# Group-norm moments taken in chunks inside the strips, and key projections moved beside the logits

**Profile.** The page is one execution under the profiler, slowest core; times in us unless marked ns, Lnnn a source line. Parts: engine busy times, 40 slices in busy tenths (PEclk is TensorE's granted clock), DMA queues, the critical chain, the costliest instruction groups (busy, mean ns, idle before and its releaser), DMA issues.

```text
span 5995.6 us, 296026 instructions
## 1 busy us (share of the span) xinstructions
PE 4951.6 (83%) x125589; PEld 3498.2 (58%) x125589; DVE 3670.1 (61%) x6377; ACT 2236.8 (37%) x4706; POOL 2198.1 (37%) x2548
## 2 busy tenths in 40 slices
PE   0058888888888888888888898888888888888887
PEld 0036666666666666666666666666666666666665
DVE  5736666566666666666655665666656666566665
ACT  0024433334344443344333343433333434334333
POOL 3123343333433334243343334333342433434343
PEclk9989999999999999999999999999999999999999
DMA  7845455444545445454454545544454544545444
GB/s 253 300 120 151 130 157 153 140 140 136 153 149 152 147 132 162 131 159 145 133 163 127 149 133 153 156 137 148 131 157 135 159 144 135 163 127 158 139 141 145
DMA packets 436687, 905.46 MB, mean 151 GB/s; under 512 B 67738, under 2 KB 277602, under 8 KB 435074
## 3 DMA queue, kind: packets, MB, share of 16 engines
q1 hardware_dynamic: 359458, 653.50, 36.3%
q0 software_dynamic: 75872, 232.37, 12.4%
HBM read 564.44 MB, written 321.20 MB: 148 GB/s over the span
## 4 chain that ended last, share of the span: by engine, by line
PE 57%; DVE 15%; issue 14%; DMA 7%; POOL 3%; ACT 2%; SPq 1%; DVEq 0%; POOLq 0%; ACTq 0%
PE pvb L690 14%; PE stb L672 8%; PE proj L590 7%; DVE rr L978 7%; PE proj L608 7%; PE proj L578 6%; PE mxb L651 6%; PE stb L665 5%; PE proj L560 4%; DVE nm L972 3%; DVE vt L884 3%; DMA qs<-q_mem 2%; DMA k_mem<-knat 2%; ACT qnat L788 1%; DMA bl<-b_mem 1%
## 5 line engine op out<-in xcount | busy, mean ns | idle before, releaser
L828 ACT ACTIVATE prob<-stb 128x512 f32<-128x512 f32 (+1 forms) x2496 | 1276.8, 562 | 1883.6 <-PE stb L672 1883.5
L972 DVE TENSOR_REDUCE nm<-mxb 128x2 f32<-128x448 f32 x2322 | 1350.9, 617 | 527.5 <-PE mxb L651 523.4
L512 POOL TENSOR_TENSOR ostage<-osc,ostage 128x256 f32<-128x256 f32 x576 | 415.9, 730 | 2635.0 <-DVE osc L982 2633.4
L690 PE MATMUL pvb<-prob,vt 128*32 128x64 f32 (+1 forms) x27648 | 1125.6, 247 | 80.2 <-issue 80.1
L690 PE MATMUL pvb<-prob,ones 128*32 128x64 f32 (+1 forms) x27648 | 1106.6, 244 | 78.3 <-issue 78.2
L978 DVE RECIPROCAL rr<-pvb 128x256 f32<-128x256 f32 x576 | 1008.0, 1750 | 139.5 <-PE pvb L690 136.4
L651 PE MATMUL mxb<-ks,qs 128*64 128x256 f16 x9288 | 778.2, 279 | 150.1 <-DVE nm L972 132.4
L690 PEld LDWEIGHTS pvb<-prob,vt 128*32 128x32 f32 x27648 | 714.4, 114 | 315.1 <-issue 312.6
L672 PE MATMUL stb<-qs,ks 128*64 128x128 f16 (+1 forms) x19968 | 806.0, 225 | 78.2 <-issue 78.0
L690 PEld LDWEIGHTS pvb<-prob,ones 128*32 128x32 f32 x27648 | 766.6, 113 | 92.9 <-issue 90.3
L672 PEld LDWEIGHTS stb<-qs,ks 128*64 128x64 f16 x19968 | 600.1, 114 | 368.2 <-issue 345.5
(11 more groups left out here) (68 smaller groups left out, 4030.8 us busy)
## 6 DMA issues: line engine op xcount, KB each, us to landing
ks<-k_mem SPq DMA_DIRECT2D x588, 208.0 KB, 3.5
qs<-q_mem SPq DMA_DIRECT2D x582, 192.0 KB, 5.0
k_mem<-knat SPq DMA_DIRECT2D x196, 416.0 KB, 3.1
ostage<-in_x POOLq DMA_DIRECT2D x392, 192.0 KB, 2.9
q_mem<-qnat SPq DMA_DIRECT2D x196, 384.0 KB, 2.8
b_mem<-qnat SPq DMA_DIRECT2D x194, 384.0 KB, 3.1
out_x<-ostage POOLq DMA_DIRECT2D x384, 192.0 KB, 5.5
qs<-in_x SPq DMA_DIRECT2D x64, 768.0 KB, 6.9
```

Source lines behind the costliest of these rows:

```text
L690: mm = nc.tensor.matmul(o, v, prob[:, g, h].rearrange("p r q -> p (r q)")[:, c0:c0 + n], start=(blk == m and m % 2 == 0 and g == 0 and kin ...
L828: nc.scalar.activation(prob[:, g, :, r0:r0 + n, :], stb[g][:].rearrange("p (h r q) -> p h r q", h=GH, r=2)[:, :, r0:r0 + n, :], ACT.Exp).t ...
L972: nc.vector.tensor_reduce(nm[:, m // 6, 2 * g:2 * g + 2, m % 6], windows, axis=AX.XY, op=ALU.max, negate=True).then_inc(max_done, 1)
```

**Starting point.**

| | before |
|---|---|
| median of 3 runs | 5992.26 us |
| profiled execution, its own time | 5997.18 us |
| its span | 5995.6 us |
| mean granted TensorE clock | 0.959 of full speed |
| TensorE matmul busy | 4951.6 us (83%) |
| TensorE weight load busy | 3498.2 us (58%) |
| VectorE busy | 3670.1 us (61%) |
| ScalarE busy | 2236.8 us (37%) |
| POOL busy | 2198.1 us (37%) |
| `reciprocal` of `window` (L978), VectorE | 1008.0 us, 576 instructions |
| `tensor_reduce` of `maxima` (L972), VectorE | 1350.9 us, 2322 instructions |

**Reference program.**

```python
# x: (8, 256, 96, 96) float32; 8 heads of 32, blocks of 8x8 queries, halo 3 -> windows of 14x14 keys
g = x.reshape(8, 32, 8, 96, 96)                     # group norm: 32 groups of 8 channels
v = ((g - g.mean((2, 3, 4))) / sqrt(g.var((2, 3, 4)) + 1e-5)).reshape(x.shape)
q = einsum('bchw,oc->bohw', v, q_weight)
kv = pad(einsum('bchw,oc->bohw', v, kv_weight), 3)  # zeros around
# per block: 64 queries against the 196 keys of its window
attn = softmax(q @ k.T * 32**-0.5 + rel_height + rel_width)
return x + attn @ v_                                # back in image layout
```

**Modification.**

- Only image 0's moments are taken before the first strip. Those of image b+1 are taken during image b: POOL loads chunks of 4 rows (`load_chunk`), three per strip in strips 0 to 7, and VectorE takes their moments at the end of steps 4, 8 and 12 (`chunk_moments`). In strip 8 they are aggregated (step 2), averaged over groups by two new tasks G (steps 3 and 6), and turned into scales (step 8), which POOL reads from `cur`. The chunk tile shares its place with the edge rows.
- The moments and weights of the opening have tiles and semaphores of their own. `ks`, `bl` and four of five slots of `xs` are no longer cleared. The tasks of `PRO` wait for the segment that they read, and no longer for all four.
- `("K", 2, 0, 0)` goes from step 1 to 2, `("K", 2, 0, 1)` from 2 to 3, `("K", 2, 1, 0)` from 10 to 5.
- SyncE issues the second half of the shifts ahead of the first group's keys.

```diff
-    steps[1] = [("K", 2, 0, 0)]
-    steps[2] = [("K", 2, 0, 1), ("B", 1, 0, 0)]
-    steps[3] = [("N", 0, 1), ("B", 1, 0, 1)]
+    steps[2] = [("K", 2, 0, 0), ("B", 1, 0, 0)]
+    steps[3] = [("N", 0, 1), ("K", 2, 0, 1), ("B", 1, 0, 1)] + ([("G", 0)] if group else [])
     steps[4] = [("V", 1, 0)] + ([("W", 1, 0)] if low else []) + [("B", 1, 1, 0)]
-    steps[5] = ([("Z", 0)] if edge else []) + [("B", 1, 1, 1)]
-    steps[6] = [("Q", 2, 0, 0)]
+    steps[5] = ([("Z", 0)] if edge else []) + [("K", 2, 1, 0), ("B", 1, 1, 1)]
+    steps[6] = [("Q", 2, 0, 0)] + ([("G", 1)] if group else [])
...
-    steps[10] = [("N", 1, 0), ("K", 2, 1, 0)]
+    steps[10] = [("N", 1, 0)]
     steps[11] = [("K", 2, 1, 1)]
...
-PRO = [("Z", 0), ("Z", 1), ("K", 0, 0, 0), ("K", 0, 0, 1), ("K", 0, 1, 0), ("K", 0, 1, 1),
+PRO = [("G", 0), ("G", 1), ("Z", 0), ("Z", 1), ("K", 0, 0, 0), ("K", 0, 0, 1), ("K", 0, 1, 0), ("K", 0, 1, 1),
...
-            with sp.Fori(0, IMGS) as b:
-                for n in range(NB):
-                    sp.wait_ge(stat_used, b * NB + (n + 1))
-                    sp.dma_start(chunk[n % NSTAT], x[b, :, :, BLOCK * n:BLOCK * n + BLOCK, :]
+            for n in range(NB):
+                if n >= NSTAT:
+                    sp.wait_ge(stat_used, n - NSTAT + 1)
+                sp.dma_start(chunk[n % NSTAT], x[0, :, :, BLOCK * n:BLOCK * n + BLOCK, :]
...
+                    store_shift(1, p0 + at(t, ("N", 0, 1)))
                     store_k(0, p0 + at(t, ("K", 2, 0, 1)), k0 + (t + 2) * MK)
-                    store_shift(1, p0 + at(t, ("N", 0, 1)))
...
-            nc.gpsimd.memset(ks[:].rearrange("p h s c -> p (h s c)"), 0.0).then_inc(zeros_set, 1)
-            nc.gpsimd.memset(xs[:].rearrange("p s k h m q -> p (s k h m q)"), 0.0).then_inc(zeros_set, 1)
+            nc.gpsimd.memset(xs[:, kslot(EDGE)].rearrange("p k h m q -> p (k h m q)"), 0.0).then_inc(zeros_set, 1)
...
+            def load_chunk(b, n):
+                for h in range(HALVES):
+                    pool.dma_start(schunk[:, h], x[b, h, :, SROWS * n:SROWS * n + SROWS, :].rearrange("p r w -> p (r w)"))\
+                        .then_inc(chunk_in, 16)
...
+                    if t <= STATS:
+                        if t:
+                            pool.wait_ge(chunk_done, c0 + 3 * t)
+                            pool.sem_inc(passed, 1)
+                        if t < STATS:
+                            load_chunk(b1, 3 * t)
+                        else:
+                            load_edge(b1)
 
                     pool.wait_ge(proj_done, p0 + (at(t - 1, ("V", 0, 3)) + 1))
                     if t == NB - 3:
+                        pool.wait_ge(table_set, b2)
...
                         nc.gpsimd.tensor_tensor(here, osc[:, w % 2], here, ALU.add).then_inc(res_done, 1)
+                        if t < STATS and w in (0, 2):
+                            n = 3 * t + w // 2 + 1
+                            pool.wait_ge(chunk_done, c0 + n)
+                            pool.sem_inc(passed, 1)
+                            load_chunk(b1, n)
...
-                if k == 0:
-                    pe.wait_ge(xs_ready, 4)
-                task(0, item, k, k, {"x": 4, "q": MQ, "m": 12})
+                if item[0] not in "GNB":
+                    pe.wait_ge(xs_ready, 1 if item[0] in "ZW" else 2 + item[1])
+                task(0, item, k, k, {"x": 2 + item[1], "q": MQ, "m": 12, "g": 0})
...
+            def chunk_moments(n, landed):
+                dve.wait_ge(chunk_in, landed)
+                for h in range(HALVES):
+                    st = nc.vector.bn_stats(bst[:, h, n, :], schunk[:, h, :])
+                st.then_inc(chunk_done, 1)
...
+                        if t == STATS and s == 2:
+                            dve.wait_ge(chunk_done, u0 + 2 * NB)
+                            dve.sem_inc(passed_dve, 1)
+                            aggregate(g0)
                         for item in PLANS[t][s]:
-                            task(t, item, p0 + at(t, item), at(t, item))
+                            task(t, item, p0 + at(t, item), at(t, item), g0)
+                        if t == STATS and s == 8:
+                            dve.wait_ge(xs_ready, x0 + (5 + t))
+                            dve.sem_inc(passed_dve, 1)
+                            scales(g0, r0)
                         for ahead, unit in units(s, True):
                             maxima((t + ahead) % NB, unit, m0 + (24 * t + 24 * ahead + unit))
+                        if t < STATS and s in (4, 8, 12):
+                            n = 3 * t + s // 4 - 1
+                            chunk_moments(n, c0 + 32 * (n + 1))
```

More of the change, by code:

```diff
@@ L30 @@
 NSTAT = 6
+STATS = NB - 4
+SROWS = 4
 WINDOWS = NB // 2
@@ L144, in build @@
         xraw = sb("xraw", [P, 2, HALVES, ROWPX], F32)
-        xedge = sb("xedge", [P, HALVES, HALO * SIDE], F32)
+        schunk = sb("schunk", [P, HALVES, SROWS * SIDE], F32)
+        xedge = schunk[:, :, 0:HALO * SIDE]
         xn = sb("xn", [P, BLOCK, PITCH], F32)
@@ L162, in build @@
         ident = sb("ident", [P, P], F32)
-        table = sb("table", [P, IMGS + 1, 4], F32)
         cur = sb("cur", [P, 4], F32)
+        mean8 = sb("mean8", [P, P], F32)
+        bst = sb("bst", [P, HALVES, 2 * NB, 6], F32)
+        mv = sb("mv", [P, HALVES, 2], F32)
+        stat = sb("stat", [P, 6, HALVES], F32)
         wraw = vt[:].rearrange("p m c -> p (m c)")[:, 0:3 * HALVES * CH].rearrange("p (w c) -> p w c", w=3)
         rraw = vt[0:96].rearrange("p m c -> p (m c)")[:, 3 * HALVES * CH:3 * HALVES * CH + 4 * BLOCK * DH]
[L168 to L173, removed]
         rtmp = prob[0:96].rearrange("p g h r q -> p (g h r q)")[:, 0:4 * BLOCK * DH]
@@ L205, in build @@
         passed_pe = sem("passed_pe")
+        passed_dve = sem("passed_dve")
         moments = sem("moments")
-        averaged = sem("averaged")
+        w_in = sem("w_in")
+        gn_step = sem("gn_step")
+        chunk_in = sem("chunk_in")
+        chunk_done = sem("chunk_done")
         rooted = sem("rooted")
@@ L240, in build, with edge_rows @@
         STEPS = 2 * TILES
-        N_CONST = 16 * (3 + 5 + HEADS)
-        ZEROS = 6
+        N_CONST = 16 * (4 + HEADS)
+        ZEROS = 4
         HEAD = 2
+        def edge_rows(nat):
+            return nat.rearrange("p (m q) -> p m q", q=NQ)[:, :, HALO * BLOCK:2 * HALO * BLOCK]
         block = ctx.enter_context(nc.Block())
@@ L251, in _ @@
             for i, w in enumerate((wq, wk, wv)):
-                sp.dma_start(wraw[:, i, :], w.rearrange("p h c -> p (h c)")).then_inc(const_in, 16)
-            sp.dma_start(rraw, relr).then_inc(const_in, 16)
+                sp.dma_start(wraw[:, i, :], w.rearrange("p h c -> p (h c)")).then_inc(w_in, 16)
+            sp.dma_start(rraw, relr).then_inc(w_in, 16)
+            for n in range(NB):
+                if n >= NSTAT:
+                    sp.wait_ge(stat_used, n - NSTAT + 1)
+                sp.dma_start(chunk[n % NSTAT], x[0, :, :, BLOCK * n:BLOCK * n + BLOCK, :]
+                             .rearrange("h p r w -> p h (r w)")).then_inc(stat_in[n % NSTAT], 16)
             sp.dma_start(masks[:], masks_c).then_inc(const_in, 16)
@@ L414, in _ @@
             pool.wait_ge(zeros_set, ZEROS)
-            pool.wait_ge(table_set, 1)
             def load_edge(b):
@@ L452, in normalise @@
                               for k in range(2))
+                    pool.wait_ge(pool_step, 3 * h + 1)
+                    nc.gpsimd.tensor_scalar(hi, padded, 1.0, None, ALU.mult).then_inc(pool_step, 1)
                     pool.wait_ge(pool_step, 3 * h + 2)
-                    nc.gpsimd.tensor_scalar(hi, padded, 1.0, None, ALU.mult).then_inc(pool_step, 1)
+                    nc.gpsimd.tensor_tensor(lo, padded, hi, ALU.subtract).then_inc(pool_step, 1)
                     pool.wait_ge(pool_step, 3 * h + 3)
-                    nc.gpsimd.tensor_tensor(lo, padded, hi, ALU.subtract).then_inc(pool_step, 1)
-                    pool.wait_ge(pool_step, 3 * h + 4)
                 if u == NB - 1:
@@ L460, in normalise @@
                     nc.gpsimd.memset(below[:, :, HALO * BLOCK:2 * HALO * BLOCK], 0.0).then_inc(pool_step, 1)
-                    pool.wait_ge(pool_step, 8)
+                    pool.wait_ge(pool_step, 7)
                 pool.sem_inc(xs_ready, 1)
@@ L471, in _ @@
             load_edge(0)
+            pool.wait_ge(stat_used, NB)
             load_seg(0, 0)
@@ L475, in _ @@
             load_stage(0, 1)
+            pool.wait_ge(table_set, 1)
             pool.wait_ge(xedge_in, 32)
-            normalise(0, EDGE)
+            normalise(EDGE)
             pool.wait_ge(x_in[0], XIN)
-            normalise(0, 0)
+            normalise(0)
             load_seg(0, 2)
             pool.wait_ge(x_in[1], XIN)
-            normalise(0, 1)
+            normalise(1)
             load_seg(0, 3)
             pool.wait_ge(x_in[0], 2 * XIN)
-            normalise(0, 2)
+            normalise(2)
             load_seg(0, 4)
@@ L532, in _ @@
```

(96 more changed lines are left out.)

29 lines of the change are left out of this document (11 added, 18 removed).

**Forecast.** The prediction took the opening, with VectorE's moments of all eight images, to lie wholly on the path. Its sum was 5992 - 260 + 90 + 30 - 45 = 5807 us, lowered to 5790, range 5690 to 5885.

**Outcome.** The kernel takes 5829.36 us (median of 4 runs, 5822.71 to 5848.15) against 5993.43 us of the kernel before beside it: the medians lie 164 us apart. The forecast was 5790 us, with a range of 5690 to 5885.

A forecast was written before the change was run, and what follows sets the result against it.

The forecast's parts named there:

- The opening: Before the first strip: the first strip starts some 245 to 270 us earlier; 260 us taken off.
- the moments of seven images: In the opening on VectorE: leaving seven images' moments to later takes 170 us out of a stage wholly on the path.
- the clearing of tiles: In the opening: cleared `ks` and most of `xs` go, and moments need no longer wait for them; about 25 us.
- an earlier start of TensorE: In the opening: TensorE may start after the first normalised segment and not after four; about 50 us.
- The moments in the strips: On VectorE in the strips: 177 us of moment instructions, half of it, 90 us, put on the path.
- The averages: Aggregation, two averages and the square root cost perhaps 4 us per image, 30 us added.
- the slower case: All 177 us on the path, chunk loads behind POOL's stores stall VectorE 115 us, no key gain: 6024 us; slower 0.03.
- The moved keys: In the strips: bigger key matmuls beside the logits' 64 small matmuls fill some of 168.5 us lost to issue; 45 us off.
- The last step of the forecast: From the sum of 5807 us down to 5790, since POOL has slack and more of the moments may hide.

**Why the prediction was right in its sum, and wrong in some of its terms.**

**The main cause.** The change is faster because the opening is shorter by 259.9 us: the first strip starts at 148.2 us and no longer at 408.1 us. With the key projections where they were, and with neither chunk loads nor chunk moments in the strips, the kernel took 0.9596 of the time before (95% interval 0.9565 to 0.9626), so the opening with its averages alone is worth 242 us of 5993 us. What the strips give back leaves 157 us. In the order in which the runs add the parts: opening -242, chunk loads +104, moments +85, moved keys -104, in sum -157 us, which is the ratio of 0.9738 (0.9712 to 0.9763). Each of the three later parts is uncertain by 24 to 28 us.

**The opening: right in its total, with two terms off.** The forecast took 260 us off: the moments of seven images that need not be waited for (170 us), the clearing of tiles (25 us) and an earlier start of TensorE after fewer normalised segments (about 50 us). These are 245 us; the other 15 had no term of their own. The trace has 259.9 us. The moments took 194.6 us and take 22.2, which is 172 us and right. They start at 14.2 us and no longer at 68.2 us, 54 us earlier and not 25: VectorE first waited 62.4 us, until the load of the constant `in_keyhot` ended, and it now waits 8.4 us, for the weights and the position tables alone, so the wait for constants was worth more than the forecast had for the clearing; the two were not run apart. From the last moment to TensorE's first projection it is 20.2 us and no longer 61.3, which gives 41 us, and from there to the first strip 91.6 us and no longer 84.1, which takes 7.5 back: 34 us and not 50. The term that was too small and the one that was too large made up for each other, which was luck.

**The moments in the strips: right.** The forecast put half of 177 us of new work on VectorE on the path, 90 us. The work took 194 us. Taking it out of the finished kernel gave 110 us, and 85 us with the keys put back. The places were right in part: chunks at steps 8 and 12 stand ahead of a division and of the next maxima, and steps 9 and 1 grew by 0.92 and 0.83 us in strips 0 to 7. Of this 0.42 us came back in step 2 and 0.31 us in step 5, and the chunk at step 4 shows little.

**The averages: right in kind, too large.** 30 us were forecast for aggregates, averages and square root. With the loads, the moments and the key moves taken out, strip 8, which holds them, is 1.65 us longer than before (58.67 against 57.02 us); 8 images give 13 us.

**The loads of the chunks: the term that was missing.** The sum had nothing for them; they stood only in the slower case, as stalls of VectorE behind POOL's queue. They cost 104 us with the keys in their old place and 59 us with the keys moved, both measured without the moments. Some of it is such stalls: with the keys moved VectorE waited 62.6 us in all for chunks to land, and in strip 9 POOL's residual came late for 2.5 us per image (20.3 us of waiting, and 2.8 us without loads). The other part is issue, idle time for which the profile shows no wait: TensorE's matmuls lost 518 us to it with loads and 467 us without (keys in their old place). Beside that the matmuls themselves were busy for 5005.6 us with the loads and 4938.2 us without, at a granted clock of 0.944 against 0.960. These parts overlap, and they were not separated.

**The moved keys: right in kind, too small.** 45 us were forecast, since big key matmuls should fill some of the issue waits of the small logits matmuls. Putting the keys back, and with them the order of SyncE's stores, cost 104 us; without moments they are worth 129 us, without loads and moments 84 us. The move from step 10 to step 5 alone gives 84 us of the 104. It takes 1.02 us from step 10, and steps 4 to 7 together do not become longer by the matmuls that they take in; 442 us of idle time end in issue and no longer 538. The other two moves, with SyncE's order, bring issue down to 366 us, but what they take from it comes back as waits for DMA (13 us to 91 us), and their gain of 20 us is not clear of noise. With all of it the same matmuls are busy for 4964.3 us and not 4992.5 us, at a granted clock of 0.964 and not 0.952. How much of the gain is the shorter idle time and how much the higher clock was not separated.

**The errors cancel in part, by luck.** The loads left out and the keys valued at less than half were errors of opposite sign, so the sum of 5807 us was only 22 us off. The last step of the forecast, from 5807 down to 5790 us because POOL had slack and more of the moments might hide, went the wrong way: POOL's slack did not keep its loads off the path. The slower case of 6024 us left out the 30 us for averages that the sum had.

**What the issue waits are.** In the kernel before and after alike, TensorE stops in the middle of runs of equal matmuls: 272 of the 302 stops over 0.4 us that end in issue before the change, and 232 of 246 after it, lie between two matmuls of one line. The profile's instruction queue moved 1034 packets and 16.94 MB, 16 KB each. By the packet times, 294 of the 302 stops (445 of 471 us) ended 1.15 to 1.65 us after such a packet had landed, and 235 of 246 (335 of 366 us) after the change. The packets come 5.4 us apart on average, so a moment taken at random falls into that interval in 9% of cases. These stops are waits for instructions, as far as times can show it. The Trainium skill, "Runtime: NRT & Kernel Launch", section "Instruction fetch mechanics", says that instructions are refilled in blocks of 16 KiB and that crossing to the next block is "mostly hidden". The size agrees with the 1034 packets of 16 KB in this profile; that it is mostly hidden does not agree with this kernel, where 471 us before and 366 us after are idle time without another cause in the profile.

That other transfers delay the packets fits the traces. In the kernel before, of the quarter of packets that landed when the DMA engines had been busiest in the 4 us before (over 0.83 of the time), 71% were followed by such a stop, and of the quarter when they had been idlest (under 0.23) 3%. In steps 2 to 5 alone, where the small matmuls of the logits stand, the shares are 93% and 36%. The packets themselves take about 1.1 us whether a stop follows or not, so what differs is not the time of their own transfer. That TensorE also uses up its instructions faster in those steps is a second cause that this does not exclude; the fetch itself was not changed in any run.

**What to carry to other kernels.**

Work that is moved out of an opening that lies wholly on the path was worth its whole time there (172 us of moments), but price every part of it where it lands: the compute, and also its transfers and the queue that issues them. Look for stretches in which the costliest waits are for issue and the matmuls are many and small; here one move of big matmuls into such a step was worth 84 us, while two more, with a changed order of stores, traded issue waits for waits on loads and gave nothing clear of noise. Where two parts of a change are judged by runs, take one out with and without the other: here the loads cost 104 us or 59 us, depending on where the keys stood.

**What the runs showed of the hardware that was not expected.**

- With the keys in their old place and the chunk moments in the strips, TensorE stood idle once for 5.20 us between two of four equal matmuls, with no wait that the profile shows, and the granted clock stood at half (1.2 GHz) for a part of the 4.95 us in which it went on (0.66 of full speed on average). Transfers that TensorE does not use go with more of both: without chunk loads and moments the run had 467 us of such idle time and a clock of 0.960, and with the loads alone put back 518 us and 0.944.
- 97% of TensorE's stops without a visible wait (294 of 302, kernel before) ended 1.15 to 1.65 us after a packet of 16 KB had landed on the instruction queue, where chance would give 9%.
- Transfers of 75.5 MB (9.44 MB per image, 8 images) cost 104 us of 5993 us with the keys in their old place and 59 us with the keys moved, though the DMA engines were busy only 49% of the strips' time before. The average did not tell the cost: where the engines had been busy for over 0.83 of 4 us, 71% of the instruction packets were followed by a stop, and 3% where they had been busy for under 0.23.
